# A graph layer on one core: statistics ahead of h2 copies, four banks for h2, and keys behind the last strips

## What was changed

VectorE takes all statistics and scales ahead of all h2 copies, and the third panel's column sums go behind the clearing of h2's extra column. The h2 blocks go through four banks of the other half of PSUM. W1 is turned and multiplied by W2 at the start, in the still unused pair of banks, with semaphores of their own; ScalarE copies the transposes of a quarter after it has normalised the next. In the hand-over only the first two transposes stay between the strips; the others and all keys follow the last strip. Every second pair of keys and queries goes to the accumulators' banks, and the two products of a pair change places.

```diff
     return tasks
 
 
-START = [("xt", 0), ("xt", 1), ("xt", 2), ("xt", 3), ("gk", 0), ("gk", 1), ("xt", 4), ("xt", 5), ("gk", 2),
+START = [("xt", 0), ("xt", 1), ("xt", 2), ("xt", 3), ("xt", 4), ("xt", 5), ("gk", 0), ("gk", 1), ("gk", 2),
          ("xt", 6), ("xt", 7), ("gk", 3)]
-START_AFTER = {10: START[0:2], 12: START[2:4], 13: START[4:5], 14: START[5:6]}
-START_LATE = 6
+START_AFTER = {10: START[0:2]}
+START_LATE = 2
 
 
 def order_of_step(step):
...
         qs_set = sem("qs_set")
         one_set = sem("one_set")
         rows_set = sem("rows_set")
+        w2_in = sem("w2_in")
+        w1t_full, w1t_set, w12_full, w12_set = map(sem, "w1t_full w1t_set w12_full w12_set".split())
+        key_full, key_set = sem("key_full"), sem("key_set")
         scaled_set = sem("scaled_set")
         att_set = sem("att_set")
         strip_done = sem("strip_done")
...
 
         TR_H = 0
         TR_A1 = TR_H + NT // 2
-        TR_W1 = TR_A1 + 1
-        TR_X = TR_W1 + 1
+        TR_X = TR_A1 + 1
         PR_H2 = 0
-        PR_W12 = PR_H2 + NT
-        PR_GK = PR_W12 + 1
+        PR_GK = PR_H2 + NT
         Y_KINDS = (("use_mix", "use_spread"), ("mix", "second"))
 
         uses = {"xt": (1, 0, 0), "gk": (0, 2, 0), "next_gk": (0, 2, 0), "means": (0, 1, 0), "logits": (0, 0, 0), "flip": (4, 0, 0),
...
                 key = (step, kind, t)
                 TRU[key], PRU[key], YU[key] = ntr, npr, ny
                 a, b, c = uses[kind] if (step == 0 or kind != "mix") else (0, 1, 1)
+                b = 0 if kind == "gk" and t % 2 else b
                 ntr, npr, ny = ntr + a, npr + b, ny + c
-        GK_DONE = [PRU[(0, "gk", NQ - 1)] + 2, PRU[(0, "next_gk", NQ - 1)] + 2]
+        GK_DONE = [PRU[(0, "gk", NQ - 2)] + 2, PRU[(0, "next_gk", NQ - 1)] + 2]
 
         LN_PARTS = tuple((QT * q, QT * q + QT) for q in range(NQ)) * 2 + ((0, NT - 2), (NT - 2, NT))
         LN2, LN3 = NQ, 2 * NQ
...
             for i in range(NQ):
                 part = slice(i * QT, (i + 1) * QT)
                 sp.dma_start(Xb[:, part, :], rows(x)[:, part, :]).then_inc(x_in[i], 16)
-            sp.dma_start(W1s, rows(W1)).then_inc(w1_in, 16)
-            sp.dma_start(W2s, W2).then_inc(w1_in, 16)
+            sp.dma_start(W1s, rows(W1)).then_inc(w2_in, 16)
+            sp.dma_start(W2s, W2).then_inc(w2_in, 16)
 
             def load_quarter(c):
                 if c >= 2:
...
                      tr[:, n % 2, :].rearrange("p (c n) -> p c n", c=KD)).then_inc(tr_free, 1)
 
             nc.scalar.preload_act_table_set("natural_log_exp_and_others")
+            def w1_turned():
+
+                act.wait_ge(w1t_full, 1)
+                copy(W1T, pr[0:DA, 0, 0:D]).then_inc(w1t_set, 1)
+
+            def w12():
+
+                act.wait_ge(w12_full, 1)
+                parts = pr[:, 1, 0:KD * DA].rearrange("p (c n) -> p c n", c=KD)
+                copy(W12[:, :, 0, :], parts)
+                copy(W12[:, :, 1, :], parts).then_inc(w12_set, 1)
+
+            w1_turned()
             for n in range(NQ):
                 roots(n)
                 for t in range(*LN_PARTS[n]):
                     normalise(t, n)
-                for q in (2 * n, 2 * n + 1):
-                    flipped(TR_H + q, q)
+                if n:
+                    for q in (2 * n - 2, 2 * n - 1):
+                        flipped(TR_H + q, q)
+                else:
+                    w12()
+            for q in (2 * NQ - 2, 2 * NQ - 1):
+                flipped(TR_H + q, q)
 
             def rows_of(c):
 
...
                 act.wait_ge(act_done, both)
                 nc.scalar.activation(rows_pr[:, :, part], rows_pr[:, :, part], ACT.Exp,
                                      scale=-1.0).then_inc(rows_set, 1)
-
-            def w12():
-
-                act.wait_ge(tr_full, TR_W1 + 1)
-                copy(W1T, tr[0:DA, TR_W1 % 2, 0:D]).then_inc(tr_free, 1)
-                act.wait_ge(pr_full, PR_W12 + 1)
-                parts = pr[:, PR_W12 % 2, 0:KD * DA].rearrange("p (c n) -> p c n", c=KD)
-                copy(W12[:, :, 0, :], parts)
-                copy(W12[:, :, 1, :], parts).then_inc(pr_free, 1)
 
             def scaled(k):
 
...
             nc.scalar.activation(sv[:], h2[:, :, D + 1], ACT.Exp, bias=shifts[:, 3:4], scale=ALPHA).then_inc(qs_set, 1)
             rows_of(0)
             act.wait_ge(qs_set, 1)
-            w12()
             for k in range(NQ * NT):
                 c, j = k // NT, k % NT
                 scaled(k)
...
                         if t == 4:
                             for i in range(*LN_PARTS[LN2 + NQ - 1]):
                                 elu_parts(i)
-                            roots(LN2 + NQ - 1)
-                        if t == 6:
-                            for i in range(*LN_PARTS[LN2 + NQ - 1]):
-                                normalise(i, LN2 + NQ - 1)
                         flipped(u, t)
                     if kind in ("gk", "next_gk"):
+                        half, col = t // 2, t % 2
+                        part = slice(half * DA, (half + 1) * DA)
+                        keys_t = KT[part, col * BANK:(col + 1) * BANK]
+                        queries_t = GT[:, t * BANK:(t + 1) * BANK]
+                    if kind == "gk" and t == 1:
+                        roots(LN2 + NQ - 1)
+                        for i in range(*LN_PARTS[LN2 + NQ - 1]):
+                            normalise(i, LN2 + NQ - 1)
+                    if kind == "gk" and t % 2:
+
+                        act.wait_ge(key_full, t)
+                        copy(keys_t, Lp[part, t - 1, :]).then_inc(key_set, 1)
+                        act.wait_ge(key_full, t + 1)
+                        copy(queries_t, Lp[:, t, :]).then_inc(key_set, 1)
+                    elif kind in ("gk", "next_gk"):
                         if kind == "next_gk":
                             act.wait_ge(l_full, NT)
                         act.wait_ge(pr_full, v + 1)
-                        copy(GT[:, t * BANK:(t + 1) * BANK], pr[:, v % 2, :]).then_inc(pr_free, 1)
+                        if kind == "gk":
+                            copy(keys_t, pr[part, v % 2, :]).then_inc(pr_free, 1)
+                        else:
+                            nc.scalar.activation(keys_t, pr[part, v % 2, :], ACT.Copy,
+                                                 accum_out=key_sums[part, col:col + 1]).then_inc(pr_free, 1)
                         act.wait_ge(pr_full, v + 2)
-                        half, col = t // 2, t % 2
-                        part = slice(half * DA, (half + 1) * DA)
-                        keys_t = KT[part, col * BANK:(col + 1) * BANK]
-                        if kind == "gk":
-                            copy(keys_t, pr[part, (v + 1) % 2, :]).then_inc(pr_free, 1)
-                        else:
-                            nc.scalar.activation(keys_t, pr[part, (v + 1) % 2, :], ACT.Copy,
-                                                 accum_out=key_sums[part, col:col + 1]).then_inc(pr_free, 1)
+                        copy(queries_t, pr[:, (v + 1) % 2, :]).then_inc(pr_free, 1)
                     if kind == "means":
                         act.wait_ge(pr_full, v + 1)
                         copy(row_means[:].rearrange("p t c -> p (t c)"), pr[:, v % 2, 0:2 * NT],
...
             def h2_rows(t):
                 n = PR_H2 + t
                 pe.wait_ge(tr_free, TR_H + t // 2 + 1)
-                ring(pr_free, n)
+                ring(pr_free, n, depth=4)
                 for c in range(KD):
-                    last = nc.tensor.matmul(pr[:, n % 2, 0:D + 2], XT[:, c, t * P:(t + 1) * P], We[:, c, 0:D + 2],
+                    last = nc.tensor.matmul(Lp[:, n % 4, 0:D + 2], XT[:, c, t * P:(t + 1) * P], We[:, c, 0:D + 2],
                                             start=c == 0, stop=c == KD - 1)
                 last.then_inc(pr_full, 1)
 
+            pe.wait_ge(w2_in, 32)
+            for c in range(KD):
+                last = nc.tensor.transpose(pr[0:DA, 0, c * P:(c + 1) * P], W1s[:, c, :], ident[:])
+            last.then_inc(w1t_full, 1)
             for c in range(NQ):
                 for q in (2 * c, 2 * c + 1):
                     flip_rows(TR_H, 0, q)
+                if c == 0:
+                    pe.wait_ge(w1t_set, 1)
+                    for i in range(KD):
+                        last = nc.tensor.matmul(pr[:, 1, i * DA:(i + 1) * DA], W1T[:, i * P:(i + 1) * P], W2s,
+                                                start=True, stop=True)
+                    last.then_inc(w12_full, 1)
                 if c:
                     for t in range(*LN_PARTS[c - 1]):
                         h2_rows(t)
...
             nc.tensor.transpose(tr[0:NT, TR_A1 % 2, 0:P], h2[:, :, D], ident[:]).then_inc(tr_full, 1)
             for c in range(NQ):
                 a1_row(c)
-            pe.wait_ge(w1_in, 16 * 10)
-            ring(tr_free, TR_W1)
-            for c in range(KD):
```

(46 more changed lines are left out.)

## The program it belongs to

```python
h = relu(layernorm(x))
h2 = h @ W
a = leaky_relu(h2 @ attn_l + (h2 @ attn_r).T, 0.2)
nomi = exp(a - max(a, axis=1)) * adj
x = x + elu(nomi / (sum(nomi, axis=1) + 1e-9) @ h2)
X = relu(layernorm(x))
# S = adj + I, Rf = S by its row sums, Rb = S by its column sums
for s in range(2):
    logits = (Xa @ W1) @ W2 @ (Xa @ W3).T
    A = softmax(logits kept by top-p 0.9)
    Xf, Xb, Xa = Rf @ Xf, Rb @ Xb, A @ Xa
    Z += Xf @ U1[s] + Xb @ U2[s] + Xa @ U3[s]
x = x + layernorm(X + Z) * gamma + beta
```

## Where the time went without the edit

| What | us |
|---|---|
| Median of 3 runs (1142.26 to 1143.63) | 1143.32 |
| Time of the profiled execution | 1146.81 |
| Span of the profiled execution | 1145.0 |
| TensorE busy in it | 981.6 (86%) |
| VectorE busy in it | 931.1 (81%) |
| ScalarE busy in it | 656.0 (57%) |
| GpSimd busy in it | 144.2 (13%) |

### Its profile

How to read it: one execution, slowest core, us unless ns; L and a number is a source line. 1 busy time by engine, 2 the same in 40 slices (tenths; PEclk the granted TensorE clock), 3 DMA queues, 4 the chain that set the end, 5 groups by cost and what they waited for, 6 DMA issues and landing times.

```text
span 1145.0 us, 13031 instructions
## 1 busy us (share of the span) xinstructions
PE 981.6 (86%) x3847; PEld 652.0 (57%) x3847; DVE 931.1 (81%) x3097; ACT 656.0 (57%) x1356; POOL 144.2 (13%) x157
## 2 busy tenths in 40 slices
PE   3589999594599999999979985999979996999993
PEld 2467776272457667676648552446455564546662
DVE  3479995369896989889899417998999999999988
ACT  3265785428276868678672324727584858668310
POOL 0000000101021121111111010130210110021215
PEclk9889999797799999999979986999999998999997
DMA  9303310121101021110201000211111010111122
GB/s 321 127 0 147 147 74 1 73 78 70 36 2 75 0 74 38 37 56 19 74 1 37 1 1 1 74 74 38 37 37 37 7 69 0 38 37 38 37 83 74
DMA packets 14858, 62.16 MB, mean 54 GB/s; under 512 B 1984, under 2 KB 8384, under 8 KB 8384
## 3 DMA queue, kind: packets, MB, share of 16 engines
q1 hardware_dynamic: 14784, 61.30, 14.5%
HBM read 57.10 MB, written 4.19 MB: 54 GB/s over the span
## 4 chain that ended last, share of the span: by engine, by line
PE 42%; DVE 38%; ACT 14%; issue 4%; DMA 1%; DVEq 0%; SPq 0%; ACTq 0%
PE banks L943 23%; PE banks L1054 7%; DVE mbuf L1291 5%; DVE arena L1377 4%; DVE arena L1168 4%; ACT lifted L725 3%; ACT lifted L722 3%; DVE nmax L1263 3%; PE banks L962 3%; PE banks L933 3%; PE banks L974 3%; DVE arena L1172 3%; DVE mbuf L1371 3%; DVE arena L1506 2%; ACT arena L557 2%
## 5 line engine op out<-in xcount | busy, mean ns | idle before, releaser
L943 PE MATMUL banks<-arena 128*128 128x256 f32 (+1 forms) x1024 | 349.5, 493 | 9.0 <-ACT arena L557 9.0
L943 PEld LDWEIGHTS banks<-arena 128*128 128x128 f32 x1024 | 190.8, 192 | 126.1 <-issue 112.2
L943 PE MATMUL banks<-Xn,arena 128*128 128x256 f32 (+1 forms) x1024 | 240.3, 383 | 0.7 <-ACT arena L557 0.7
L943 PEld LDWEIGHTS banks<-Xn,arena 128*128 128x128 f32 x1024 | 188.6, 191 | 38.7 <-issue 14.5
L557 ACT ACTIVATE arena<-banks 128x512 f32<-128x512 f32 (+2 forms) x206 | 105.3, 530 | 144.6 <-PE banks L962 87.7
L542 POOL TENSOR_TENSOR Xb<-Xb,arena 128x256 f32<-128x256 f32 x96 | 98.7, 1028 | 596.6 <-ACT arena L557 504.4
L1263 DVE TENSOR_REDUCE nmax<-banks 128x1 f32<-128x2048 f32 x32 | 73.0, 2282 | 92.4 <-PE banks L974 92.4
L1377 DVE MAX8 arena<-mbuf 128x8 f32<-128x64 f32 x1024 | 136.0, 214 | 2.2
L1291 DVE SCALAR_TENSOR_TENSOR mbuf<-arena,th 128x2048 uint8<-128x2048 f32 x56 | 132.7, 2407 | 0.8
L804 ACT ACTIVATE arena<-banks,nmax 128x2048 f32<-128x2048 f32 x32 | 63.0, 1968 | 120.9 <-DVE nmax L1263 120.9
L991 PE MATMUL banks<-arena 128*128 128x257 f32 x512 | 117.5, 389 | 9.8 <-DVE arena L1172 9.8
(11 more groups left out here) (180 smaller groups left out, 1060.5 us busy)
## 6 DMA issues: line engine op xcount, KB each, us to landing
arena<-in_adj SPq DMA_DIRECT2D x48, 1024.0 KB, 4.8
Xb<-in_x SPq DMA_DIRECT2D x4, 512.0 KB, 8.4
x_scratch<-Xb SPq DMA_DIRECT2D x1, 2048.0 KB, 6.3
arena<-x_scratch SPq DMA_DIRECT2D x1, 2048.0 KB, 9.5
out<-Xb SPq DMA_DIRECT2D x2, 896.0 KB, 4.1
U12s<-in_L_gnn_U SPq DMA_DIRECT2D x4, 256.0 KB, 9.9
U3s<-in_L_gnn_U SPq DMA_DIRECT2D x2, 256.0 KB, 8.9
arena<-in_L_gnn_W SPq DMA_DIRECT2D x1, 256.0 KB, 2.7
```

The lines of the kernel that those rows point to most:

```text
L943: last = nc.tensor.matmul(pr[:, n % 2, 0:width], panel[:, j * P:(j + 1) * P], right[:, j, 0:width], start=j == 0, stop=j == NT - 1)
```

## Timing with the edit

The edit saved 2.6% of the run time.

The changed kernel takes 1113.37 us, median of 4 runs (1112.72 to 1114.90); beside it the kernel before took 1143.47 us. The ratio is 0.9736, with a 95% interval of 0.9719 to 0.9753: 30.1 us are gone.

A forecast was written before the change was run, and what follows sets the result against it. Two serial stretches were taken to bound the change: the opening to the first strip, and the hand-over from last strip to first logits. With the rest shifting rigidly, 1143.3 - 15.5 - 14 = 1114 us, range 1106 to 1124.

The forecast's parts named there:

- The opening: Start up to the first strip of attention weights: with statistics first and four banks, the first strip starts about 15.5 us earlier.
- Two smaller terms: Opening: about 2 us go back as ScalarE's first roots follow W1's copy; about 2.5 us leave the wait after the maximum.
- A step that was off: Opening: what is left is a ScalarE chain of about 4.7 us a quarter, then PE's sixteen h2 blocks.
- near 43: Opening: the last h2 copy, at 58.07 us before, was put near 43 us.
- The strips: Between strips: without two key blocks of 3.43 us each and two transposes, VectorE gets the last denominators about 9 us earlier.
- The last stretch: Last denominators to first logits: 27.2 us falls to near 22 us, key matmuls running while ScalarE and VectorE finish the last quarter.
- all after the first logits shifts rigidly: After the first logits: everything should only move earlier, with its length unchanged.
- The way to slower: First sixteen strips: gaps lower TensorE's clock, twice 1.9 us each; with half-clock keys near 1147 us; slower 0.02.

## Review

### Why the prediction was right, and where a step was off

Predicted were 1114 us (1106 to 1124), measured 1113.37 us. The main cause is the program order of VectorE in the opening, and of TensorE between the last strips: work that others waited for stood behind work that nobody needed yet. With the new opening and the old hand-over (the stretch from the last strips to the first logits) the kernel took 1127.43 us, 15.6 us below the 1143.01 us before; the hand-over brings the remaining 14.1 us.

The opening, 15.5 us predicted. Right: by the run with the old hand-over 15.6 us, in the traces 15.5 to 16.8 us earlier at the first strip. The reason given was that VectorE copied h2 blocks and summed panels before it served the next quarter's statistics. Putting only these back between the statistics, with four banks and the early product W1 W2 kept, moved the first strip from 48.96 to 67.72 us and the whole to 1131.93 us; ScalarE again waited, 11.1 us for one set of scales. The four banks are needed as well, but less: with two, and the new order, the kernel took 1118.74 us, 5.4 us more. These two prices, 18.6 and 5.4 us, were each found by taking one piece out of the changed kernel; together they exceed the gain of 15.6 us, so they are not parts of a sum. What the early product W1 W2 and ScalarE's new order give by themselves was not tried apart. The Trainium skill, in "PSUM — Partial Sum Buffer", section "Engine vs sequencer instructions", says that "ScalarE/VectorE/GpSimdE queues are strict FIFO". The traces agree: before the change ScalarE's roots for the third quarter were out at 23.85 us, and VectorE came to the scale made of them at 32.31 us, behind four copies, a column sum and the fourth quarter's statistics (timeline: start, duration, engine, line, operation):

```profile
32.31 0.15 DVE L1091 TENSOR_TENSOR yt<-y 128x4 f32<-128x4 f32 x1
```

The prediction set no price on TensorE's clock in the opening, where it also weighs. Before, TensorE stood still for 6.65 us ahead of the third quarter's transposes and for 4.71 us ahead of the fourth's, the granted clock was 0.50 in the stretches from 33 to 39 us and from 47 to 49 us, and the sixteen matmuls of the h2 blocks behind each gap took 4.93 and 4.20 us of the chain of waits. After, sixteen such matmuls take 3.49 and 3.50 us. By the two traces that is 2.1 us of the 16.8 us; it stands behind these waits and is put down to them, which was not tried apart.

Two smaller terms came out near their size. About 2 us were to go back because ScalarE's first roots follow W1: the first normalisation starts at 16.18 us against 14.38 us, 1.8 us later, and the second at 22.31 us against 19.62 us, 2.7 us later, as ScalarE also copies the product W1 W2 between the two. About 2.5 us less were forecast between the maximum and the first strip, and 7.66 us became 5.21 us. But only the product W1 W2 left that wait. The prediction also counted a column sum out of it, and this was misread: the sum ran from 52.84 us, ahead of the maximum at 58.07 us, and now runs behind it, from 44.65 us, where VectorE would have waited.

A step that was off: what is left of the opening was said to be a chain on ScalarE of 4.7 us a quarter, and then TensorE's sixteen h2 blocks. Normalisations stand 4.39 us apart (22.31, 26.70, 31.09 us), but the blocks do not come behind the fourth of them: from 25.00 us on, behind the second quarter, the chain of waits runs over TensorE's transposes and h2 blocks, while ScalarE goes on beside them. The chain then runs over a column sum of 2.19 us on VectorE that the prediction had left out. The overlap and the column sum work against each other, so that the last h2 copy ended at 43.7 us, near the "near 43" with 2 us given back; that it came so close is in part luck.

The strips, about 9 us predicted by taking two key blocks of 3.43 us and two transposes out from between them. Right: the way from the first strip to the last denominators went from 136.08 to 126.64 us, 9.44 us. It was 126.64 us in two further executions with the new hand-over and another opening, and 136.01 us with the old hand-over behind the new opening. With one key block put back, it was 130.41 us and the whole took 2.2 us more, though the intervals of the two ratios overlap. How much of the hand-over the further banks for keys and ScalarE's new order give by themselves stays open.

The last stretch, denominators to first logits, 27.2 us to about 22 us. The size was right (27.24 to 21.75 us); the step that failed is its reason. The prediction gave it to keys that run beside the last quarter's work, and left TensorE's clock out of this term. Before, TensorE stood still for 8.73 us ahead of the third key block; the granted clock fell to 0.50, and the last two blocks took 6.4 and 6.0 us instead of 3.43 us each, 5.6 us of loss. The rows of before are a row of the timeline, two of the chain of waits (start, duration, engine, tile, line, count), and a stretch with its busy times, in which the third column from the right is the granted clock:

```profile
211.38 3.78 PE L933 MATMUL banks<-XT,W 128*128 128x512 f32 x4 [8.73 <-ACT XT L557]
...
211.38 6.40 PE banks L933 x8
...
222.35 6.03 PE banks L933 x8
...
223.00:225.00 2.00, 2.00 (x3) 0.67 (x2) 0.00 (x0) 0.00 (x0) 1.24 (x1) 0.50 0.00 0
```

After, TensorE works from the last strip on, three blocks run at full clock, and only the last one is hit, behind a gap of 2.21 us: 5.38 us, about 2 us of loss. So by subtraction some 3.6 us of the 5.49 us are clock, and under 2 us the overlap itself; this split is worked out from the two traces, not isolated. That the clock weighs is shown by the run with the old hand-over behind the new opening, where the same program reached its first logits after 24.31 us instead of 27.24 us with its last block at full clock. Against that execution the gain is 2.56 us, of which 1.1 us are clock by the same working and 1.5 us the overlap. So the overlap is worth 1.5 to 1.9 us in either comparison, and that the size of 5.2 us came out in the two traces is in part luck of the execution that was traced. The Trainium skill, in "TensorE: Matmul & The Clock Gate", Part 1, says that a gate lets through half of TensorE's clock when the engine has not been busy; the traces agree, with 0.85 us instead of 0.43 us from one matmul of 512 columns to the next in the stretches at 0.50.

That all after the first logits shifts rigidly was right: 915.95 and 915.75 us. The way to slower, a clock lowered through the first sixteen strips, did not come: the granted clock over the first 20 us from the first strip was 0.84, before 0.81 in the same stretch. VectorE, with its column sums, is the busier engine there, 19.66 of the 20 us against 17.49 us of TensorE.

### What to carry to other kernels

Where two engines feed each other, read an engine's waits against its partner's program order: a wait whose inputs are old is a place in a queue, and moving the short work that others need ahead of the long work that they don't adds no work (VectorE was busy for 931.1 us before and 929.5 us after). Such a new order needs room, here two more banks (5.4 us are lost without them), because the consumer now comes late and the producer must run ahead. And keep off the last steps of a stage what only the next stage needs, if the next stage has idle time on that engine; that work then also fills gaps behind which TensorE's clock was lower here.

### What the runs showed that was not expected

Equal programs differ by the moment at which the clock falls or recovers: the same first 16 matmuls of the h2 blocks, behind equal gaps, took 4.27, 5.24 and 5.50 us in three executions of the same opening, and the first strip stood at 48.96, 50.02 and 50.27 us. There the matmuls themselves show it, with 639 ns for the slowest and 378 ns for the fastest; the profile's first record of the granted clock, 1.00, stands at 28.0, 30.0 and 30.5 us, and ahead of it the column reads 1.00 without a record. The same gap of 2.21 us before the last key block was followed by a granted clock of 0.50 in the changed kernel (5.38 us) and by 1.00 in the run with VectorE's h2 copies put back between the statistics (1.96 and 1.88 us for its two products). A difference of 1 to 3 us between two single traces of this kernel, as the 24.31 and 27.24 us of the old hand-over, can be this alone.
